# A two-layer graph kernel: layer 0's one-hots of the sums on ScalarE as Relu(1 - (n - loc)^2) in place of VectorE's comparison

**Profile.** The page is one execution under the profiler, slowest core; times in us unless marked ns, Lnnn a source line. Parts: engine busy times, 40 slices in busy tenths (PEclk is TensorE's granted clock), DMA queues, the critical chain, the costliest instruction groups (busy, mean ns, idle before and its releaser), DMA issues. The chain is left out here.

```text
span 7049.5 us, 112480 instructions
## 1 busy us (share of the span) xinstructions
PE 4392.3 (62%) x22945; PEld 3794.2 (54%) x22946; DVE 4106.0 (58%) x12176; ACT 2441.2 (35%) x8541; POOL 3406.8 (48%) x3442
## 2 busy tenths in 40 slices
PE   6997555555555555555554277666676676666666
PEld 3886444444444444444443276666575666666666
DVE  8998555555565656555556455555555554555555
ACT  4997111111111111111112444444444444444444
POOL 1333555455455555455552355555554554555553
PEclk8999666666666666666665566666766666666666
DMA  1001322222222222222221222121121121111121
GB/s 36 25 23 30 88 79 78 77 78 83 77 83 79 77 81 84 76 81 77 80 79 44 52 48 47 46 47 46 45 48 44 45 48 44 45 45 46 45 46 45
DMA packets 207847, 413.78 MB, mean 59 GB/s; under 512 B 67539, under 2 KB 99664, under 8 KB 207348
## 3 DMA queue, kind: packets, MB, share of 16 engines
q0 software_dynamic: 135696, 327.48, 17.9%
q1 hardware_dynamic: 69816, 77.93, 3.7%
q10 hardware_dynamic: 1836, 4.03, 0.2%
HBM read 363.51 MB, written 42.45 MB: 58 GB/s over the span
## 5 line engine op out<-in xcount | busy, mean ns | idle before, releaser
L888 POOL DMA_INDIRECT h_rows<-h_table,idx_ring x1668 | 1588.5, 952 | 1598.2 <-PE psum L1542 876.1
L888 POOL DMA_INDIRECT kv_rows<-kv_table,idx_ring x1643 | 1625.4, 989 | 1484.5 <-issue 911.5
L1118 PE MATMUL psum<-vx,hot 128*128 128x136 f32 x3336 | 874.7, 414 | 1018.7 <-DVE acc L1151 878.7
L1118 PEld LDWEIGHTS psum<-vx,hot 128*128 128x128 f32 x3336 | 700.6, 288 | 1167.6 <-DVE acc L1151 983.9
L1585 DVE SCALAR_TENSOR_TENSOR h_sb<-h_sb,corr,psum 128x129 f32 x1668 | 582.0, 349 | 848.6 <-PE psum L1542 469.3
L1532 PE MATMUL psum<-ident,hotl 128*128 128x128 f32 x1668 | 412.3, 396 | 947.3 <-DVE highs L1611 874.4
L1151 DVE TENSOR_TENSOR acc<-acc,psum 128x136 f32 x1668 | 487.8, 292 | 873.5 <-remote 691.3
L1066 ACT ACTIVATE vx<-clip 128x32 f32<-128x32 f32 x417 | 95.2, 229 | 2233.2 <-DVE clip L1195 1677.9
L1532 PEld LDWEIGHTS psum<-ident,hotl 128*128 128x128 f32 x1668 | 270.4, 199 | 1021.9 <-issue 897.1
L1107 PE MATMUL psum<-q_sb,hotT 128*128 x3336 | 713.8, 380 | 32.8 <-issue 27.5
L1542 PE MATMUL psum<-h_rows,hotw 128*128 128x129 f32 x3336 | 708.4, 383 | 3.4 <-DVE h_sb L1585 2.9
(11 more groups left out here) (224 smaller groups left out, 5830.6 us busy)
## 6 DMA issues: line engine op xcount, KB each, us to landing
hand<-kv_table SPq DMA_DIRECT2D x3200, 1.0 KB
h_rows<-h_table,idx_ring POOLq DMA_INDIRECT x1668
own_rows<-own SPq DMA_DIRECT2D x104, 256.0 KB
own<-own_rows SPq DMA_DIRECT2D x104, 256.0 KB
kv_rows<-kv_table,idx_ring POOLq DMA_INDIRECT x1643
kv_table<-kv SPq DMA_DIRECT2D x21, 256.0 KB, 2.1
out<-q_sb SPq DMA_DIRECT2D x2, 1536.0 KB
h_sb<-h_now SPq DMA_DIRECT2D x21, 128.0 KB, 2.0
```

The costliest lines, as they stand in the source:

```text
L888: pool.indirect_dma_start(out=G[:, k, j, :], out_offset=None, in_=table, in_offset=bass.IndirectOffsetOnAxis(ap=idx[:, k, j:j + 1], axis=0 ...
L1118: last = nc.tensor.matmul(S_ps[j // HALF][:, j % HALF, :], hot[:, k, j * P:(j + 1) * P], vx[:, k, j, :], start=True, stop=True)
```

**Timings so far.**

| what | value |
|---|---|
| time, median of 3 runs | 7060.58 us (7051.78 to 7068.7) |
| the profiled execution's own time | 7051.29 us |
| its span in the trace | 7049.5 us |
| PE busy | 4392.3 us, 62% |
| DVE busy | 4106.0 us, 58% |
| ACT busy | 2441.2 us, 35% |
| POOL busy | 3406.8 us, 48% |
| granted TensorE clock, mean | 0.682 |
| layer 0's edge loop (first to last `hot`) | 736.6 to 3822.1 us |

**Computes.**

```python
qE = (rowE @ Wq).reshape(evar, n_head, hd)
kE = (colE @ Wk).reshape(evar, n_head, hd)
vE = (colE @ Wv).reshape(evar, n_head, hd)
att = jnp.clip(jnp.einsum('ehd,ehd->eh', qE, kE), -10.0, 10.0)
expAtt = jnp.exp(att)
attNorm = jax.ops.segment_sum(expAtt, rows, num_segments=nvar)[rows]
res = jax.ops.segment_sum(((expAtt / (attNorm + 1e-08))[..., None] * vE).reshape(evar, d_model), rows, num_segments=nvar)
```

**Patch.**

`hot` of group g is made by ScalarE in its step g, where VectorE made it in its step g + 2. Four Square activations write (loc - n)^2 into `off`, which lies in the memory of `by_tile`; a Relu over all 512 columns writes max(0, 1 - off) into `hot`. Between them ScalarE waits on its own semaphore. VectorE's comparison goes. The four semaphores of the row transfers become two, two links of VectorE use a common semaphore, and the waits for the stored `by_tile` and for `ids` move to ScalarE's start of the loop.

```diff
@@ layer0_edges
+        off = by_tile.rearrange("p k e -> p (k e)")[:, 0:2 * GE].bitcast(f32)
-        s_hand = [sem(f"s_hand0_{k}") for k in range(FOUR)]
+        s_hand = [sem(f"s_hand0_{k}") for k in range(2)]
+        s_off = sem("s_off0")
@@ sync
-                                 ).then_inc(s_hand[u % FOUR], 16)
+                                 ).then_inc(s_hand[u % 2], 16)
@@ scalar
+            def one_hots(g, u):
+                need(act, s_hot, g)
+                for j in range(GT):
+                    last = nc.scalar.activation(off[:, j * P:(j + 1) * P], iota[:, :], ACT.Square, scale=-1.0,
+                                                bias=loc_f[:, ds(GT * g + j, 1)])
+                last.then_inc(s_off, 1)
+                act.wait_ge(s_off, g + 1)
+                nc.scalar.activation(hot[:, u % NEAR, :], off, ACT.Relu, scale=-1.0, bias=1.0).then_inc(s_hot, 1)
...
                     nc.scalar.activation(vx[:, v, :, D:AW0], clip[:, v, :].rearrange("p (j h) -> p j h", h=HEADS),
                                          ACT.Exp).then_inc(s_ex, 1)
+                    one_hots(i, u)
                     indices(i + RING0, u % RING0)
...
-                    for k in range(FOUR):
-                        act.wait_ge(s_hand[k], 16 * P // FOUR * t)
+                    for k in range(2):
+                        act.wait_ge(s_hand[k], 16 * P // 2 * t)
...
+            act.wait_ge(s_stored, 32)
+            act.wait_ge(s_ids, 16 * P // (HAND0 * GT))
             walk(act, step, HAND0, first=0, drain=0)
@@ vector
-            dve.wait_ge(s_ids, 16 * P // (HAND0 * GT))
...
-                if inside(i - 2):
-                    nc.vector.tensor_tensor(hot[:, k, :].rearrange("p (j n) -> p j n", n=P),
-                                            over(loc_f[:, ds(GT * (i - 2), GT)], P), under(iota[:, :], GT),
-                                            ALU.is_equal).then_inc(s_hot, 1)
```

More of the change, by code:

```diff
@@ L218, in sort_and_project @@
         s_filled = sem("s_filled")
-        s_shifted = sem("s_shifted")
         s_prep = sem("s_prep")
@@ L805, in _ @@
             dve.wait_ge(s_gb, 48)
-            tt(x_sb[:, :, :], x_sb[:, :, :], under(gb_sb[:, 1, :], NBLK), ALU.add).then_inc(s_shifted, 1)
-            dve.wait_ge(s_shifted, 1)
+            link(tt(x_sb[:, :, :], x_sb[:, :, :], under(gb_sb[:, 1, :], NBLK), ALU.add))
 def walk(eng, step, ring, first=-2, drain=4, peel=1):
@@ L1408, in layer1_edges @@
         s_hotT = sem("s_hotT1")
-        s_locb = sem("s_locb")
         s_hot = sem("s_hot1")
@@ L1556, in _ @@
         def _(dve):
-            nc.vector.tensor_copy(loc_b[:, :], loc_f[:, :]).then_inc(s_locb, 1)
-            nc.vector.tensor_copy(iota_j[:, :, :], over(iota[:, :], GT)).then_inc(s_locb, 1)
-            dve.wait_ge(s_locb, 2)
             link = Chain(dve, mem["links"])
+            nc.vector.tensor_copy(iota_j[:, :, :], over(iota[:, :], GT))
+            link(nc.vector.tensor_copy(loc_b[:, :], loc_f[:, :]))
             nc.vector.memset(ones[:, :], 1.0)
```

**Effect.** The kernel now needs 3.2% more time.

| kernel | time, median (lowest to highest) | ratio to the kernel before, 95% interval |
|---|---|---|
| before, same chip and time | 7064.78 us (7051.78 to 7084.74), 8 runs | |
| changed | 7294.09 us (7278.83 to 7312.9), 8 runs | 1.0322 (1.0304 to 1.0341) |

The change makes the kernel 3.2% slower, 229 us. The forecast was 7044 us with a range to 7090, so it missed.

What follows compares the result with a forecast made beforehand. SyncE's row transfers were taken to bound layer 0's steady turns, so of VectorE's 285 us only 11 (first turn) and some 3 (last groups) stay: 7060 - 14 = 7046, less a few for easier traffic; predicted 7044 us, range 6985 to 7090.

Steps and rivals of the forecast that it cites:

- Its issuing closes a loop that VectorE isn't in: SyncE bounds the steady turns: Layer 0's edge loop: SyncE's 128 row transfers, 96 to 126 us, bracket the 119.6 us turn and restart only after the copy.
- The 23.9 and 31.6 us for the same 32 transfers: SyncE's row transfers: stretches of 32 took 23.9 to 31.6 us; four come to 96 to 126 us a turn.
- Most of the 285 us only lengthens VectorE's wait for the copy: VectorE in layer 0: 684 ns a group saved, 285 us over 417 groups, mostly becomes waiting for the row copy.
- ScalarE's work fits: ScalarE in layer 0: added Squares and Relu, 1.84 us a group, 29 us a turn, should fit into its waits.
- The first turn saves 11 us: Layer 0's first turn has no rows fetched one by one, so VectorE's saving stays: 16 x 0.684 = 11 us.
- The strongest way to the other side: Behind each copy: ScalarE's catch-up delays the own-row store SyncE waits for, 2 us a turn, 50 us added, 7096 us.

**Why the prediction was wrong.**

**The main cause.** SyncE paces the steady turns of layer 0, by issuing 128 small row transfers a turn, and the change made its instructions slower. In neither kernel did more than 2.7 us ever pass between two of its instructions (22 turns), while ScalarE waited some 20 us a turn for the last of its transfers (522.5 / 25 before, 501.9 / 25 after). The time in which over 0.5 us passed from one instruction to the next rose from 78.8 to 88.6 us a turn, the rest stayed near 42, and the turn grew by 10.5 us. The slow stretches lie where GpSimd issues gathers without a pause. When GpSimd was made to wait for each group's landing, so that it issued four gathers and then paused 2.7 us, SyncE's slow time fell to 39.1 us a turn, SyncE stood still for want of work, and the changed kernel went from 1.037 to 0.992 of the kernel before, with a turn of 117.3 us. That is shown: the loss needs the unbroken gathers, and it reaches the turn through SyncE. What in the chip slows SyncE during a burst isn't shown, nor why it is slower when VectorE and ScalarE share the work in another way. Nor is it shown that without bursts the change costs nothing, as GpSimd's own pace then sets the turn and hides work behind the 39 us a turn that VectorE waits for gathers. The kernel before with the same wait had 0.985, on another chip.

**"Its issuing closes a loop that VectorE isn't in: SyncE bounds the steady turns": right that SyncE is the bound, and wrong that its time stays as it is. This is the step that failed.** The prediction took SyncE's 128 transfers a turn, 96 to 126 us, as a time that the change doesn't touch. But SyncE's pace isn't its own. Its register moves take 29 ns at the median and up to 1397 ns at times, and with VectorE's comparison gone and ScalarE's work added its slow time grew by 9.8 us a turn. The 23.9 and 31.6 us for the same 32 transfers, which the prediction quoted side by side, were the sign. It read them as bounds of a constant and not as a question. There is also a second limit close behind: with every second transfer left out the turn of the changed kernel fell only from 130.1 to 121.4 us (one run, on another chip), with nobody waiting for the rows any more.

**"Most of the 285 us only lengthens VectorE's wait for the copy": it became waiting, but elsewhere.** VectorE is busy 7.8 us a turn less and waits 17.8 us more. The wait for the copy fell, from 268.6 to 237.7 us in all. What grew was the wait marked "remote" before the additions of the sums (26.1 to 37.8 us a turn), which had been VectorE's largest wait all along and was not priced. Lining up the bursts of seven gathers or more with these waits over 22 turns: before, 78 of 110 bursts held VectorE's additions for over 4 us, from 8.9 us (median) into the burst, for 7.4 us on average; after, 87 of 112, from 7.8 us on, for 8.8. The end of a hold is set by the end of the burst, about 2 us behind its last gather. This isn't more waiting inside the bursts. With the waits for the copy and the spread row counted too, 103 of the 110 bursts held VectorE before and 91 of the 112 after, for 38.9 and 36.7 us a turn. Of the 22 waits for the copy 19 began inside a burst before, and one after. What grew are the stops of over 4 us that begin outside the bursts, from 0.7 to 19.4 us a turn.

**A second cause, not foreseen: 3.1 us a turn.** At the start of a turn VectorE stood still about 3 us before the change and mostly 6.4 to 7.0 after it, in two parts. Eight tiny instructions ahead of the loop, which only move its code, took the second part away: the turn fell to 127.0 us and the kernel to 1.020 of the kernel before. So some 24 x 3.1 = 74 us of the 229, and by the ratios rather more, hang on where the head of the shortened loop falls in the code. By which way they reach the turn is open, since SyncE paces it: SyncE's slow time fell too, from 88.6 to 84.7 us a turn, and VectorE's waits moved from the sums to the spread row. The Trainium skill, in "Runtime: NRT & Kernel Launch" under "Instruction fetch mechanics", says that a taken branch to code outside what is held makes the engine wait for a fetch. The trace agrees: while VectorE stands still behind its loop's branch, one packet of 8 KiB comes on the instruction queue before the change (1670.4 to 1673.6 us) and with the code shifted (1583.4 to 1587.0), and three after the change (1466.2 to 1472.8), the last of them in the second stop.

**"ScalarE's work fits": low in size, and it cost time.** The estimate was 306 ns a Square and 1.84 us a group; measured are 387 ns (one every 291 ns when four follow each other) and 630 ns for the Relu. ScalarE still idled 830 us of 1600 before its exponent, so it had room. Even so its work alone, with VectorE's comparison kept, made the kernel 1.2% slower, and VectorE's comparison left out alone, with nothing added to ScalarE, 2.0%; the two come near the 3.2 and 3.7% of the change. How work that fits slows SyncE is left open. With the gathers made to wait it cost nothing (0.9838 against 0.9848), where GpSimd's pace would hide it. The Trainium skill, "ScalarE: Activation LUTs" under "What ACT_TABLE_LOAD costs", has about 280 ns + 0.833 ns a column for a bias read per partition. By these figures a Square of 128 columns is estimated at 387 ns, and the trace agrees.

**"The first turn saves 11 us": no.** The first copy came at 938.8 us, where it came at 936.6.

**"The strongest way to the other side", ScalarE's backlog delaying the store that SyncE waits for, 7096 us: the right side, another way.** SyncE never waited over 2.7 us for anything in the changed kernel, so no backlog held it; and with none of ScalarE's added work the kernel was still 2.0% slower.

**What to carry to other kernels.**

An engine whose queue never stands still sets the pace even where it has no busy share, as SyncE here. Count the time from each of its instructions to the next, and split it into slow and normal. If the same instructions take 29 ns at one time and 700 or more at another, or equal stretches of issuing 24 and 32 us, the engine is being slowed, and its rate can't be used as a constant: ask what the change does to it. Where gathers are issued long ahead, breaking them into short bursts can be worth more than the work that was shifted between engines (here 4.3% for the changed kernel, 6998.74 us against 7309.77, and 1.5% for the kernel before). But a kernel that is then paced by the gathers can no longer tell what other work costs. And a shorter loop body can cost time by where the loop's head comes to lie.

**What the runs showed of the hardware.**

- While GpSimd issued up to 12 gathers in a row, one every 1.25 us, VectorE stood still for up to 9.6 us for sums that TensorE had finished by the profile's modelled ends, until some 2 us after the last gather, and SyncE's instructions took around 0.7 us each instead of 0.03 to 0.06. With a gap of 2.7 us after every four gathers there was no such hold in the profiles of three kernels, though SyncE was still slow at times (39.1 us of a turn instead of 88.6).
- The branch at the end of VectorE's loop cost about 3 us with one packet on the instruction queue, and 6.4 to 7.0 us with three, where a second stop came before the loop's third instruction.
- One gather took 989 to 991 ns on average with VectorE's comparison and 957 to 961 without, at the same pitch of 1.25 us; with the pause after every four it was 962 to 965 and 952. The Trainium skill, "GPSIMD Engine Reference" under "Specifications", says that GpSimd shares its ways into SBUF with VectorE and that instructions with two SBUF inputs contend there, as the comparison has; the sign of the difference fits, and it is too small to matter here.
- The same kernel took 7057 us on one chip and 7232 to 7237 on others.
